# A transformer layer on eight cores: one subtraction moved past another at a tile's end, transposes and normalisations moved sooner, one weight split given to VectorE

## The chip, the cores and the metric

The kernel runs on one Trainium2 chip as one program on eight cores. Each core takes an eighth of the batch, and the cores exchange nothing. The metric is the device time of the slowest core in microseconds (us), median of three runs.

## The reference

One layer of a graph transformer over 128 graphs of 64 nodes, hidden size 512, 8 heads, feed-forward size 2048, in fp32:

```
nx = layernorm(x, ln1_g, ln1_b)
q, k, v = nx @ Wq + bq, nx @ Wk + bk, nx @ Wv + bv        # 8 heads of 64
scores = where(adj, q.k / 8, -1e9)                        # within a graph
x = x + softmax(scores) @ v @ Wo + bo
nx = layernorm(x, ln2_g, ln2_b)
return x + gelu(nx @ W1 + b1) @ W2 + b2                   # exact gelu
```

A core has 16 graphs, that is 1024 tokens, in two tiles of 512 tokens; a tile has four sub-tiles of 128 tokens (two graphs).

## The kernel before

**Precision.** Every large product is taken in three passes. An operand is cut into a high part (rounded to fp32r) and a low part (what the rounding left), and TensorE adds high by low, high by high and low by high in PSUM. So each operand costs a copy on ScalarE (`cut_hi`, `hi_zT`; VectorE for the hidden layer) and a subtraction on VectorE or GpSimd (`cut_lo`, `lo_zT`, `lo_o`). One product of 128 by 512 by 512 is 12 matmuls; the text calls it a unit.

**Normalisation.** For sub-tile m, VectorE takes mean and variance of the token rows (`row_stats`, `mean_and_variance`), GpSimd raises variance plus eps to the power -1/2 (`norm_power`, one column, tensor `rstd`), and VectorE subtracts and scales (`normalise`, tensor `z` or `z_next`). TensorE transposes the result in four matmuls with the identity (`turn`, into `ps_zT` or `ps_pT`). ScalarE scales, shifts and empties the PSUM bank (`full_zT`; for sub-tile 0 VectorE does it, `full_zT0`), ScalarE rounds (`hi_zT`), VectorE subtracts (`lo_zT`). Sub-tiles 0 to 7 belong to the first layer norm, 8 to 11 (`SUBS + 0` to `SUBS + 3`) to the second layer norm of the first tile; their transposes are the MLP's input `yT`.

**Order of the work.** There is no scheduler and no loop over tiles that a compiler unrolls: each engine has its own list of instructions, written out by hand, and takes them strictly in order; semaphores join the lists. A change in the text of one engine's block is therefore a change in that engine's order and nothing else. Two PSUM banks (`ps_unit`) take the units in turn, so a unit waits until the unit before the last is emptied.

**Stages.** (1) *V stage*: `warm_up` matmuls, then the V units of the first tile's sub-tiles, `first_v(0)` to `first_v(3)`, in three passes over the four chunks of Wv. The first one takes a pass as soon as its operand parts are there: high by high, then low token part, then low weight part (which needs all four `wv_lo` chunks: three from GpSimd, the last from VectorE, `DVE_CHUNKS`). (2) Q and K units of the first tile; between the K units the transposes of the second tile. (3) The second tile's units, woven with the attention of the first tile: `scores`, `transpose_probs`, `attend` (into `ps_o`), and `project_out`, whose operands are the attention output's parts `oT_hi` (ScalarE, `out_o`) and `oT_lo` (VectorE, `lo_o`). After each `project_out(n)` VectorE adds the residual and starts the second layer norm of that sub-tile, whose `turn` follows. This stage's last steps are called the first tile's end here: unit 9 of the second tile with `attend(3)` in it, `project_out(3)`, `turn(10)`, `scores(4)`, unit 10, unit 11 with `turn(11)` in it, `hidden(0)`. (4) The MLP's first products of tile one woven with the attention of tile two, and then the MLP's two products to the end. All DMAs of stages 1 and 2 are issued by SyncE at the start, in a fixed order.

Chunk names: V0 to V3, Q0 to Q3, K0 to K3 are the four 128-row chunks of Wv, Wq, Wk.

Of the kernel before, what the change touches and what calls it, by code (L numbers as in the profile page):

```python
# [29 lines left out]
KC = DIM // P  # L30
# [3 lines left out]
SL = 4  # L34
TOK = SL * P
TILES = GRAPHS * NODES // TOK
SUBS = TILES * SL
UNITS = 3 * KC
# [27 lines left out]
def build_program():  # L66
# [26 lines left out]
    with ctx:  # L93
# [153 lines left out]
            return [t[:, k % KC, :] for t in parts], loaded  # L247

        V_CHUNK, Q_CHUNK, K_CHUNK, O_CHUNK, W1_CHUNK, W2_CHUNK = 0, KC, 2 * KC, 3 * KC, 4 * KC, 4 * KC + FC
        DVE_CHUNKS = (V_CHUNK + KC - 1, Q_CHUNK + KC - 1)  # L250

        def await_weight(pe, k):

# [93 lines left out]
        @block.gpsimd  # L347
        def _(pool):
            pool.memset(ident[:, :], 0.0).then_inc(consts_set, 1)
            pool.memset(neg_half[:, :], -0.5).then_inc(consts_set, 1)  # L350
            pool.wait_ge(consts_set, 2)
            pool.affine_select(out=ident[:, :], in_=ident[:, :], compare_op=ALU.not_equal, fill=1.0, base=0,
                               pattern=[[-1, P]], channel_multiplier=1).then_inc(consts_set, 1)

            def norm_power(m):

                pool.wait_ge(vareps_ready, m + 1)
                pool.tensor_tensor(rstd[:, m, :], var_eps[:, m, :], neg_half[:, :], ALU.pow).then_inc(rstd_ready, 1)  # L358

            def cut_lo(k):  # L360

                (hi, lo, raw), _ = weight_chunk(k)
                pool.wait_ge(w_hi_ready, k + 1)
                pool.tensor_tensor(lo, raw, hi.bitcast(FP32), ALU.subtract).then_inc(w_ready_pool, 1)  # L364

            def add_bv(n):

                i, t = n // SL, n % SL
                pool.wait_ge(unit_out, UNITS * i + ORDER[i].index(t) + 1)
                pool.tensor_tensor(v[i][:, t, :], v[i][:, t, :], bv_row[:, :], ALU.add).then_inc(v_ready, 1)  # L370

            def add_bo(n):

                pool.wait_ge(z_ready, n + 1)
                pool.tensor_tensor(rows[:, n, :], rows[:, n, :], bo_row[:, :], ALU.add).then_inc(bo_added, 1)

            def add_b2(n):

                pool.wait_ge(z_ready, SUBS + n + 1)
                pool.tensor_tensor(rows[:, n, :], rows[:, n, :], b2_row[:, :], ALU.add).then_inc(b2_added, 1)  # L380

            norm_power(0)
            norm_power(1)
            cut_lo(V_CHUNK)
            cut_lo(V_CHUNK + 1)
            cut_lo(V_CHUNK + 2)
            norm_power(2)
            norm_power(3)
            cut_lo(Q_CHUNK)
            cut_lo(Q_CHUNK + 1)  # L390
            cut_lo(Q_CHUNK + 2)
            norm_power(4)
            cut_lo(K_CHUNK)
            norm_power(5)
            cut_lo(K_CHUNK + 1)
            cut_lo(K_CHUNK + 2)
            cut_lo(K_CHUNK + 3)
            norm_power(6)
            norm_power(7)
            pool.wait_ge(bv_loaded, 16)  # L400
            for t in range(SL):
                add_bv(t)
            for c in range(KC):
                cut_lo(O_CHUNK + c)
            pool.wait_ge(bo_loaded, 16)
            for n in range(SUBS):
                add_bo(n)
            add_bv(SL)
            norm_power(SUBS)
            norm_power(SUBS + 1)  # L410
            for k in range(KC):
                cut_lo(W1_CHUNK + k)
            norm_power(SUBS + 2)
            norm_power(SUBS + 3)
            for k in range(KC):
                cut_lo(W1_CHUNK + KC + k)
                if k < SL - 1:
                    add_bv(SL + 1 + k)
            for k in range(W1_CHUNK + 2 * KC, W1_CHUNK + FC):
                cut_lo(k)  # L420
            pool.wait_ge(b2_loaded, 16)
            for n in range(SL):
                add_b2(n)
            cut_lo(W2_CHUNK)
            cut_lo(W2_CHUNK + 1)
            for t in range(SL):
                norm_power(SUBS + SL + t)
                cut_lo(W2_CHUNK + 2 + t)
            for c in range(2 + SL, FC):
                cut_lo(W2_CHUNK + c)  # L430
            for n in range(SL, SUBS):
                add_b2(n)
# [3 lines left out]
        def _(act):  # L436
            def cut_hi(k):

                (hi, _, raw), loaded = weight_chunk(k)
                act.wait_ge(loaded, 16)  # L440
                act.activation(hi, raw, ACT.Copy).then_inc(w_hi_ready, 1)  # L441
# [86 lines left out]
            full_zT(1)  # L528
            hi_zT(1)
            out_unit(0, 0)  # L530
            cut_hi(Q_CHUNK)
            full_zT(2)
            hi_zT(2)
            out_unit(0, 1)
            full_zT(3)
            hi_zT(3)
            cut_hi(Q_CHUNK + 1)
            out_unit(0, 2)
            cut_hi(Q_CHUNK + 2)
# [22 lines left out]
            exps(1)  # L562
            out_unit(1, 4)
            for n in range(1, SL - 1):
                if n > 1:
                    full_zT(SUBS + n - 2)
                out_pT(n)
                if n > 1:
                    hi_zT(SUBS + n - 2)
                exps(n + 1)  # L570
                out_o(n)
                out_unit(1, 3 + 2 * n)
                if n > 1:
                    cut_hi(W1_CHUNK)
                    cut_hi(W1_CHUNK + 1)
                out_unit(1, 4 + 2 * n)
# [56 lines left out]
        def _(dve):  # L633
# [109 lines left out]
            row_stats(1)  # L743
            normalise(0)
            mean_and_variance(1)
            full_zT0()
            normalise(1)
            lo_zT(0)
            row_stats(2)
            mean_and_variance(2)  # L750
            cut_lo(V_CHUNK + KC - 1)
            normalise(2)
            lo_zT(1)
            row_stats(3)
            mean_and_variance(3)
            normalise(3)
            lo_zT(2)
            dve.wait_ge(cols_loaded, 16)
            dve.tensor_scalar(bq_col[:, :], bq_col[:, :], QSCALE, None, ALU.mult).then_inc(bq_scaled, 1)
            lo_zT(3)  # L760
            cut_lo(Q_CHUNK + KC - 1)

            row_stats(SL)
# [19 lines left out]
            for n in range(SL - 1):  # L783
                residual(n)
                row_stats(SUBS + n)
                mean_and_variance(SUBS + n)
                if n < SL - 2:
                    apply_mask(n + 2)
                    shift(n + 2)
                normalise(SUBS + n)  # L790
                if n:
                    lo_zT(SUBS + n - 1)
                lo_o(n + 1)
                if n < SL - 2:
                    divide(n + 2)
            residual(SL - 1)
# [45 lines left out]
        def _(pe):  # L842
# [40 lines left out]
                                    c == 0, c == KC - 1)  # L883
                ins.then_inc(unit_done, 1)

            def first_v(t, turn_next_at):


                await_bank(("unit", t))
                own = slice(t * P, (t + 1) * P)  # L890
                passes = ((0, 0), (1, 0), (0, 1)) if t == 0 else ((0, 0), (0, 1), (1, 0))
                products = [(lhs, rhs, c) for lhs, rhs in passes for c in range(KC)]
                for k, (lhs, rhs, c) in enumerate(products):
                    if k == turn_next_at:
                        turn(t + 1)
                    if k == 0:
                        pe.wait_ge(zT_hi_ready, t + 1)
                    if c == 0 and lhs == 1:
                        pe.wait_ge(zT_ready, t + 1)
                    if t == 0 and lhs == rhs:  # L900
                        pe.wait_ge(w_hi_ready, V_CHUNK + c + 1)
                    elif t == 0 and rhs == 1:
                        await_weight(pe, V_CHUNK + c)
                    ins = pe.matmul(ps_unit[t % 2][:, :], (zT_hi, zT_lo)[lhs][0][:, c, own], wv[rhs][:, c, :],  # L904
                                    start=k == 0, stop=k == len(products) - 1)
                ins.then_inc(unit_done, 1)
# [123 lines left out]
            warm_up(WARM_UP[1])  # L1030
            turn(1)
            warm_up(WARM_UP[2])
            for t, turn_next_at in enumerate((None, 4, 4, None)):
                first_v(t, turn_next_at)
            for u in range(Q0, K0):
                unit(0, u)
            for c in range(KC):
# [9 lines left out]
            project_out(0)  # L1047
            for n in range(1, SL - 1):
                transpose_probs(n)
                scores(n + 1)  # L1050
                unit(1, 3 + 2 * n)
                attend(n)
                unit(1, 4 + 2 * n)
                project_out(n)
                turn(SUBS + n - 1)
            transpose_probs(SL - 1)
            unit(1, UNITS - 3, between=lambda: attend(SL - 1), before_chunk=1)
            project_out(SL - 1)
            turn(SUBS + SL - 2)
            scores(SL)  # L1060
            unit(1, UNITS - 2)
            unit(1, UNITS - 1, between=lambda: turn(SUBS + SL - 1), before_chunk=1)

            hidden(0)
            transpose_probs(SL)
# [50 lines left out]
```

## Time and profile before

| | |
|---|---|
| time, median of 3 runs | 311.71 us (311.38 to 311.81) |
| profiled execution, its own time | 311.15 us |
| its span on the slowest core (core 1) | 309.4 us; the eight cores 305.8 to 309.4 us |
| TensorE busy | 297.9 us, 96% of the span, 1789 matmuls |
| VectorE, ScalarE, GpSimd busy | 136.7, 114.6 and 105.4 us (44%, 37%, 34%) |
| the chain that ended last | TensorE 87%, ScalarE 6%, issue 2%, VectorE 2%, DMA 1% |

The span runs from a core's first to its last instruction; the rest of the execution's time, 1.75 us on the slowest core, lies around it. A row of the timeline gives the start, the duration, the engine, the line of the kernel, the operation with its output and inputs, and in square brackets how long the engine had been idle and what released it. A matmul row starts every 0.23 us when the engine is full; its 0.39 us is the time from issue to end, so rows overlap, and paces are read from starts.

### The profile page before, as it was taken

The numbers are of one execution on the slowest core, as the hardware profiler recorded it, in microseconds if no ns is written. First come the engines' busy times: TensorE is split into PE (matmuls) and PEld (weight loads), VectorE is DVE, ScalarE is ACT, GpSimd is POOL, SyncE is SP. The second block draws the span as 40 slices with busy tenths as digits, with TensorE's granted clock in tenths as the row PEclk, the third lists the DMA queues.
The fourth block names the chain that finished last, engine by engine and source line by source line (L and its number), as shares of the span: only waits on it lengthen the run. The fifth ranks groups of instructions, "written<-read, shape, count | busy, mean of one in ns | idle before, by whom it ended". The sixth has DMA issues, their size and how long they took to land.

```text
span 309.4 us, 5105 instructions; the slowest of 8 cores (305.8 to 309.4 us)
## 1 busy us (share of the span) xinstructions
PE 297.9 (96%) x1789; PEld 242.5 (78%) x1789; DVE 136.7 (44%) x232; ACT 114.6 (37%) x224; POOL 105.4 (34%) x93
## 2 busy tenths in 40 slices
PE   7899999999996999999999999999999999999995
PEld 6767887777784868777888888888888888888884
DVE  3847613567563547562785222554331211212123
ACT  2677379233464355553953112532101010010100
POOL 2626954970061006949599313700000000000000
PEclk9999999999999899999999999999999999999999
DMA  6999100013030053050470000000030000000003
GB/s 159 283 285 223 56 3 0 0 23 117 2 127 13 0 177 96 2 136 2 140 203 0 0 2 0 1 0 2 13 124 2 0 0 0 2 0 0 2 0 137
DMA packets 9737, 18.05 MB, mean 58 GB/s; under 512 B 1000, under 2 KB 1136, under 8 KB 9712
## 3 DMA queue, kind: packets, MB, share of 16 engines
q1 hardware_dynamic: 9696, 17.71, 19.6%
q8 instruction: 15, 0.25, 0.3%
q14 instruction: 10, 0.08, 0.1%
q10 hardware_dynamic: 16, 0.00, 0.0%
HBM read 15.62 MB, written 2.10 MB: 57 GB/s over the span
## 4 chain that ended last, share of the span: by engine, by line
PE 87%; ACT 6%; issue 2%; DVE 2%; DMA 1%; POOL 0%; ACTq 0%; DVEq 0%; POOLq 0%
PE ps_unit L845 17%; PE ps_unit L847 16%; PE ps_unit L846 16%; PE ps_o L845 5%; PE ps_o L847 5%; PE ps_o L846 5%; ACT zT_full L456 3%; PE ps_unit L904 3%; PE ps_pair L845 2%; PE ps_pair L847 2%; PE ps_pT L845 2%; PE ps_pT L847 2%; PE ps_pair L846 2%; PE ps_pT L846 2%; PE ps_unit L988 2%
## 5 line engine op out<-in xcount | busy, mean ns | idle before, releaser
L729 DVE CAST h_hi<-h 128x512 fp32r<-128x512 f32 x32 | 16.2, 505 | 92.7 <-PE ps_o L847 91.2
L364 POOL TENSOR_TENSOR w_lo<-w_raw,w_hi 128x512 fp32r<-128x512 f32 x32 | 43.9, 1392 | 38.9 <-ACT w_hi L441 38.8
L515 ACT ACTIVATE h<-ps_unit,cols_sb 128x512 f32<-128x512 f32 x24 | 16.5, 690 | 107.6 <-PE ps_unit L847 101.6
L845 PE MATMUL ps_unit<-yT_lo,w_hi 128*128 128x512 f32 x120 | 47.6, 397 | 0.0
L847 PE MATMUL ps_unit<-yT_hi,w_lo 128*128 128x512 f32 x120 | 46.8, 390 | 0.0
L846 PE MATMUL ps_unit<-yT_hi,w_hi 128*128 128x512 f32 x120 | 46.7, 389 | 0.0
L731 DVE TENSOR_TENSOR h_lo<-h,h_hi 128x512 fp32r<-128x512 f32 x32 | 26.7, 833 | 3.3
L847 PEld LDWEIGHTS ps_unit<-yT_hi,w_lo 128*128 128x128 f32 x120 | 22.5, 188 | 4.8
L845 PEld LDWEIGHTS ps_unit<-yT_lo,w_hi 128*128 128x128 f32 x120 | 22.5, 188 | 4.9
L846 PEld LDWEIGHTS ps_unit<-yT_hi,w_hi 128*128 128x128 f32 x120 | 22.5, 188 | 4.5
L845 PE MATMUL ps_o<-w_lo,h_hi 128*128 128x512 f32 x64 | 24.9, 389 | 0.0
L847 PE MATMUL ps_o<-w_hi,h_lo 128*128 128x512 f32 x64 | 24.9, 389 | 0.0
L846 PE MATMUL ps_o<-w_hi,h_hi 128*128 128x512 f32 x64 | 24.9, 389 | 0.0
L358 POOL TENSOR_TENSOR rstd<-var_eps,neg_half 128x1 f32<-128x1 f32 x16 | 10.2, 642 | 38.3 <-DVE var_eps L647 38.3
L441 ACT ACTIVATE w_hi<-w_raw 128x512 fp32r<-128x512 f32 x32 | 18.8, 625 | 0.0
L845 PE MATMUL ps_unit<-wo_lo,oT_hi 128*128 128x512 f32 x32 | 13.3, 414 | 2.4 <-DVE oT_lo L707 2.4
L847 PEld LDWEIGHTS ps_o<-w_hi,h_lo 128*128 128x128 f32 x64 | 12.0, 188 | 2.6
L845 PEld LDWEIGHTS ps_o<-w_lo,h_hi 128*128 128x128 f32 x64 | 12.0, 188 | 2.5
L846 PEld LDWEIGHTS ps_o<-w_hi,h_hi 128*128 128x128 f32 x64 | 12.0, 188 | 2.5
L456 ACT ACTIVATE yT_full<-ps_zT,cols_sb 128x128 f32<-128x128 f32 x24 | 9.1, 463 | 13.1 <-PE ps_zT L917 13.1
L845 PE MATMUL ps_unit<-zT_lo,wk_hi 128*128 128x512 f32 x32 | 13.2, 413 | 0.0
L640 DVE BATCH_NORM_STATS2 stats<-rows 128x6 f32<-128x512 f32 x16 | 11.0, 690 | 4.8 <-DMA rows<-x 4.0
(123 smaller groups left out, 596.3 us busy)
## 6 DMA issues: line engine op xcount, KB each, us to landing
w_raw<-W SPq DMA_DIRECT2D x16, 256.0 KB, 4.8
w_raw<-W SPq DMA_DIRECT2D x4, 1024.0 KB, 5.4
rows<-x SPq DMA_DIRECT2D x8, 256.0 KB, 10.3
out<-rows SPq DMA_DIRECT2D x8, 256.0 KB, 2.2
wv_raw<-Wv SPq DMA_DIRECT2D x4, 256.0 KB, 6.1
wq_raw<-Wq SPq DMA_DIRECT2D x4, 256.0 KB, 11.5
wk_raw<-Wk SPq DMA_DIRECT2D x4, 256.0 KB, 12.0
wo_raw<-Wo SPq DMA_DIRECT2D x1, 1024.0 KB, 15.4
```

The lines of the kernel that those rows point to most:

```text
L358: pool.tensor_tensor(rstd[:, m, :], var_eps[:, m, :], neg_half[:, :], ALU.pow).then_inc(rstd_ready, 1)
L364: pool.tensor_tensor(lo, raw, hi.bitcast(FP32), ALU.subtract).then_inc(w_ready_pool, 1)
L441: act.activation(hi, raw, ACT.Copy).then_inc(w_hi_ready, 1)
L456: act.activation(full[:, c, :], turned(m)[:, c, :], ACT.Identity, bias=beta_col[:, c:c + 1], scale=g_col[:, c:c + 1]).then_inc(zT_full_rea ...
L515: act.activation(h[:, q % RING, :], ps_unit[BANK["hidden", q]][:, :], ACT.Gelu, bias=b1_col[:, q % FC:q % FC + 1])\
L640: dve.bn_stats(stats[:, m, :], rows[:, m % SUBS, :]).then_inc(stats_ready, 1)
L729: dve.tensor_copy(h_hi[:, q % 2, :], h[:, q % RING, :]).then_inc(h_hi_ready, 1)
L731: dve.tensor_tensor(h_lo[:, q % 2, :], h[:, q % RING, :], h_hi[:, q % 2, :].bitcast(FP32), ALU.subtract)\
L845: pe.matmul(ps, lhs_hi, rhs_lo, start=start, stop=False)
L846: pe.matmul(ps, lhs_hi, rhs_hi, start=False, stop=False)
L847: return pe.matmul(ps, lhs_lo, rhs_hi, start=False, stop=stop)
L904: ins = pe.matmul(ps_unit[t % 2][:, :], (zT_hi, zT_lo)[lhs][0][:, c, own], wv[rhs][:, c, :], start=k == 0, stop=k == len(products) - 1)
```

## The change

Nine places in five engines' lists change; what is computed does not, nor does any DMA or its place.

- VectorE, start: `normalise(1)` goes ahead of `full_zT0`; `row_stats(3)` and `normalise(2)` go ahead of the cut of V3, `normalise(3)` ahead of `lo_zT(1)`; the low part of Q1 is added.
- GpSimd, start: `norm_power(2)` goes ahead of the cut of V2; the low part of Q1 is gone.
- ScalarE, V stage: `full_zT(3)` goes ahead of emptying V unit 1, the cut of Q0 to behind `hi_zT(3)`.
- TensorE, V stage: `turn(2)` stands inside `first_v(0)` (before its eleventh product) where it stood inside `first_v(1)`, and `turn(3)` inside `first_v(1)` (before its ninth) where it stood inside `first_v(2)`.
- TensorE and ScalarE, first tile: `turn(8)` and `turn(9)` follow the next `transpose_probs` where they led it; `turn(11)` stands ahead of unit 11 where it stood behind its first chunk.
- VectorE, first tile's end: `lo_o(3)` goes ahead of `lo_zT(9)`.

VectorE's list from its eighth row, at the start of the program (`z` are the outputs of `normalise`, `zT_full` of `full_zT0`, `wv_lo` the cut of V3). Before:

```order
L663 TENSOR_SCALAR zT_full<-ps_zT,ln_cols 128x128 x4
L654 TENSOR_SCALAR z<-rows,moments,rstd 128x512
L669 TENSOR_TENSOR zT_lo<-zT_full,zT_hi 128x4x128
L640 BN_STATS stats<-rows 128x6
L645 BN_AGGR moments<-stats 128x2
L647 TENSOR_SCALAR var_eps<-moments 128x1
L674 TENSOR_TENSOR wv_lo<-wv_raw,wv_hi 128x512
L654 TENSOR_SCALAR z<-rows,moments,rstd 128x512
L669 TENSOR_TENSOR zT_lo<-zT_full,zT_hi 128x4x128
L640 BN_STATS stats<-rows 128x6
```

And in the change:

```order
L652 TENSOR_SCALAR z<-rows,moments,rstd 128x512
L661 TENSOR_SCALAR zT_full<-ps_zT,ln_cols 128x128 x4
L667 TENSOR_TENSOR zT_lo<-zT_full,zT_hi 128x4x128
L638 BN_STATS stats<-rows 128x6
L643 BN_AGGR moments<-stats 128x2
L645 TENSOR_SCALAR var_eps<-moments 128x1
L638 BN_STATS stats<-rows 128x6
L652 TENSOR_SCALAR z<-rows,moments,rstd 128x512
L643 BN_AGGR moments<-stats 128x2
L645 TENSOR_SCALAR var_eps<-moments 128x1
L672 TENSOR_TENSOR wv_lo<-wv_raw,wv_hi 128x512
```

The first `z` (sub-tile 1) has moved ahead of `zT_full`, the second `z` (sub-tile 2) ahead of `wv_lo`, and the statistics of sub-tile 3 stand ahead of both.

GpSimd's list at the same place (`rstd` is `norm_power`, each 128x512 row a cut). Before:

```order
L358 TENSOR_TENSOR rstd<-var_eps,neg_half 128x1 x2
L364 TENSOR_TENSOR wv_lo<-wv_raw,wv_hi 128x512 x3
L358 TENSOR_TENSOR rstd<-var_eps,neg_half 128x1 x2
L364 TENSOR_TENSOR wq_lo<-wq_raw,wq_hi 128x512 x3
L358 TENSOR_TENSOR rstd<-var_eps,neg_half 128x1
```

And in the change:

```order
L358 TENSOR_TENSOR rstd<-var_eps,neg_half 128x1 x2
L364 TENSOR_TENSOR wv_lo<-wv_raw,wv_hi 128x512 x2
L358 TENSOR_TENSOR rstd<-var_eps,neg_half 128x1
L364 TENSOR_TENSOR wv_lo<-wv_raw,wv_hi 128x512
L358 TENSOR_TENSOR rstd<-var_eps,neg_half 128x1
L364 TENSOR_TENSOR wq_lo<-wq_raw,wq_hi 128x512 x2
```

The third cut of Wv now stands behind `rstd` of sub-tile 2, and one cut of Wq is gone.

VectorE's list at the first tile's end (`z` is `normalise(10)`, `yT_lo` is `lo_zT(9)`, `oT_lo` is `lo_o(3)`, `rows` the residual of sub-tile 3). Before:

```order
L654 TENSOR_SCALAR z<-rows,moments,rstd 128x512
L669 TENSOR_TENSOR yT_lo<-yT_full,yT_hi 128x4x128
L707 TENSOR_TENSOR oT_lo<-ps_o,oT_hi 128x4x64 x2
L716 TENSOR_TENSOR rows<-ps_unit,rows 128x512
L640 BN_STATS stats<-rows 128x6
```

And in the change:

```order
L652 TENSOR_SCALAR z<-rows,moments,rstd 128x512
L705 TENSOR_TENSOR oT_lo<-ps_o,oT_hi 128x4x64 x2
L667 TENSOR_TENSOR yT_lo<-yT_full,yT_hi 128x4x128
L714 TENSOR_TENSOR rows<-ps_unit,rows 128x512
L638 BN_STATS stats<-rows 128x6
```

The two subtractions have changed places, and nothing else there.

The diff, without the parts that only restate these orders:

```diff
-        DVE_CHUNKS = (V_CHUNK + KC - 1, Q_CHUNK + KC - 1)
+        DVE_CHUNKS = (V_CHUNK + KC - 1, Q_CHUNK + 1, Q_CHUNK + KC - 1)
...
             out_unit(0, 0)
-            cut_hi(Q_CHUNK)
             full_zT(2)
             hi_zT(2)
+            full_zT(3)
             out_unit(0, 1)
-            full_zT(3)
             hi_zT(3)
+            cut_hi(Q_CHUNK)
             cut_hi(Q_CHUNK + 1)
...
             for n in range(1, SL - 1):
+                out_pT(n)
                 if n > 1:
                     full_zT(SUBS + n - 2)
-                out_pT(n)
-                if n > 1:
                     hi_zT(SUBS + n - 2)
...
                 normalise(SUBS + n)
-                if n:
-                    lo_zT(SUBS + n - 1)
+                if n == 1:
+                    lo_zT(SUBS)
                 lo_o(n + 1)
+                if n == 2:
+                    lo_zT(SUBS + 1)
...
                     if k == turn_next_at:
-                        turn(t + 1)
+                        turn(t + 2)
...
-            for t, turn_next_at in enumerate((None, 4, 4, None)):
-                first_v(t, turn_next_at)
+            first_v(0, 10)
+            first_v(1, 8)
+            first_v(2)
+            first_v(3)
...
             for n in range(1, SL - 1):
                 transpose_probs(n)
+                if n > 1:
+                    turn(SUBS + n - 2)
                 scores(n + 1)
                 unit(1, 3 + 2 * n)
                 attend(n)
                 unit(1, 4 + 2 * n)
                 project_out(n)
-                turn(SUBS + n - 1)
             transpose_probs(SL - 1)
+            turn(SUBS + SL - 3)
             unit(1, UNITS - 3, between=lambda: attend(SL - 1), before_chunk=1)
             project_out(SL - 1)
             turn(SUBS + SL - 2)
             scores(SL)
             unit(1, UNITS - 2)
-            unit(1, UNITS - 1, between=lambda: turn(SUBS + SL - 1), before_chunk=1)
+            turn(SUBS + SL - 1)
+            unit(1, UNITS - 1)
```

## Rows read from the trace of the kernel before

**Rows 1.** Spans and mean granted clock of two cores, from the view of all.

```profile
core 1: 309.4 us, clock 0.994
...
core 5: 307.2 us, clock 1.000
```

**Rows 2.** What TensorE waited for, core 1: total us, times, longest us.

```profile
PE ps_unit L845 <- DVE oT_lo L707: 2.4, 1, 2.4
...
PE ps_unit L904 <- ACT zT_hi L465: 1.3, 2, 0.6
...
PE ps_unit L988 <- ACT yT_hi L465: 0.5, 1, 0.5
PE ps_o L957 <- ACT probsT L489: 0.3, 1, 0.3
```

**Rows 3.** Timeline of core 1, first tile's end, all engines: start us, us, instruction.

```profile
93.64 0.55 POOL L358 TENSOR_TENSOR rstd<-var_eps,neg_half 128x1 f32<-128x1 f32 x1 [0.52 <-DVE var_eps L647]
...
94.00 0.66 ACT L495 ACTIVATE oT_hi<-ps_o 128x256 fp32r<-128x256 f32 x2 [1.15 <-PE ps_o L957]
...
94.29 0.55 DVE L654 TENSOR_SCALAR z<-rows,moments,rstd 128x512 f32<-128x512 f32 x1 [0.80 <-POOL rstd L358]
...
95.76 0.39 PE L847 MATMUL ps_unit<-wv_hi,zT_lo 128*128 128x512 f32 x1
96.16 0.63 ACT L465 ACTIVATE yT_hi<-yT_full 128x512 fp32r<-128x512 f32 x1
...
96.89 0.69 DVE L669 TENSOR_TENSOR yT_lo<-yT_full,yT_hi 128x512 fp32r<-128x512 f32 x1 [2.05 <-ACT yT_hi L465]
97.50 0.75 DVE L707 TENSOR_TENSOR oT_lo<-ps_o,oT_hi 128x256 fp32r<-128x256 f32 x2
98.55 0.47 PE L845 MATMUL ps_unit<-wo_lo,oT_hi 128*128 128x512 f32 x1 [2.41 <-DVE oT_lo L707]
...
102.97 0.60 PE L917 MATMUL ps_zT<-ident,z 128*128 128x128 f32 x4
```

**Rows 4.** Stage table, core 1, one us: busy us by engine, then PEclk, DMA.

```profile
100.00:101.00 1.00, 1.00 (x4) 0.81 (x3) 0.00 (x0) 0.00 (x0) 0.00 (x0) 0.50 0.06 16
```

**Rows 5.** The chain that ended last, one matmul after the slow stretch: start, us.

```profile
104.62 0.23 PE ps_unit L846
```

**Rows 6.** Timeline of core 1, last transpose of the first tile's end.

```profile
107.23 0.60 ACT L473 ACTIVATE v<-ps_unit 128x512 f32<-128x512 f32 x1 [1.33 <-PE ps_unit L847]
...
107.66 0.60 PE L917 MATMUL ps_zT<-ident,z 128*128 128x128 f32 x4
```

**Rows 7.** Timeline of core 1, V stage, VectorE, GpSimd and the first Q matmul.

```profile
7.14 0.55 POOL L358 TENSOR_TENSOR rstd<-var_eps,neg_half 128x1 f32<-128x1 f32 x1 [1.15 <-DVE var_eps L647]
...
8.06 1.37 DVE L663 TENSOR_SCALAR zT_full<-ps_zT,ln_cols 128x128 f32<-128x128 f32 x4 [1.06 <-PE ps_zT L917]
...
11.94 0.15 DVE L647 TENSOR_SCALAR var_eps<-moments 128x1 f32<-128x1 f32 x1
12.05 1.82 DVE L674 TENSOR_TENSOR wv_lo<-wv_raw,wv_hi 128x512 fp32r<-128x512 f32 x1
...
16.83 0.55 POOL L358 TENSOR_TENSOR rstd<-var_eps,neg_half 128x1 f32<-128x1 f32 x1 [2.55 <-DVE var_eps L647]
...
17.35 1.29 POOL L364 TENSOR_TENSOR wq_lo<-wq_raw,wq_hi 128x512 fp32r<-128x512 f32 x1
17.49 1.44 DVE L654 TENSOR_SCALAR z<-rows,moments,rstd 128x512 f32<-128x512 f32 x1 [0.80 <-POOL rstd L358]
...
26.55 0.39 PE L845 MATMUL ps_unit<-zT_lo,wq_hi 128*128 128x512 f32 x1
```

**Rows 8.** Timeline of core 5, V stage, VectorE, GpSimd and the first Q matmul.

```profile
8.20 0.55 POOL L358 TENSOR_TENSOR rstd<-var_eps,neg_half 128x1 f32<-128x1 f32 x1 [1.15 <-DVE var_eps L647]
8.71 1.27 POOL L364 TENSOR_TENSOR wv_lo<-wv_raw,wv_hi 128x512 fp32r<-128x512 f32 x1
...
12.65 0.69 DVE L674 TENSOR_TENSOR wv_lo<-wv_raw,wv_hi 128x512 fp32r<-128x512 f32 x1
...
26.09 0.39 PE L845 MATMUL ps_unit<-zT_lo,wq_hi 128*128 128x512 f32 x1
```

More of the change, by code:

```diff
@@ L385, in _ @@
             cut_lo(V_CHUNK + 1)
+            norm_power(2)
             cut_lo(V_CHUNK + 2)
-            norm_power(2)
             norm_power(3)
             cut_lo(Q_CHUNK)
-            cut_lo(Q_CHUNK + 1)
             cut_lo(Q_CHUNK + 2)
@@ L745, in _ @@
             mean_and_variance(1)
+            normalise(1)
             full_zT0()
-            normalise(1)
             lo_zT(0)
@@ L750, in _ @@
             mean_and_variance(2)
+            row_stats(3)
+            normalise(2)
+            mean_and_variance(3)
             cut_lo(V_CHUNK + KC - 1)
-            normalise(2)
+            normalise(3)
             lo_zT(1)
-            row_stats(3)
-            mean_and_variance(3)
-            normalise(3)
             lo_zT(2)
@@ L760, in _ @@
             lo_zT(3)
+            cut_lo(Q_CHUNK + 1)
             cut_lo(Q_CHUNK + KC - 1)
@@ L884, in unit, with first_v @@
                 ins.then_inc(unit_done, 1)
-            def first_v(t, turn_next_at):
+            def first_v(t, turn_next_at=None):
                 await_bank(("unit", t))
```

## The prediction

> **What bounds the kernel now.** I read the table of cores first, then what TensorE waited for, then the timeline around each wait, then the stage table for the clock. TensorE is busy 96% of the span and leads 87% of the chain, so time can only be won where it stands still or runs slow. The list of its waits is short [rows 2]: 2.4 us at the first tile's end for `oT_lo`, twice 0.6 us in the V stage for `zT_hi`, 0.5 us ahead of `hidden(0)`, 0.3 us in unit 9. The change aims at all four.
>
> Two cores give a check on what lies where. Core 1 starts its Q units at 26.55 us and core 5 at 26.09 [rows 7, 8]; their spans are 309.4 and 307.2 [rows 1]. From the first Q matmul to the end that is 282.85 us on core 1 and 281.1 on core 5. The difference, 1.75 us, is a stretch of core 1 at the lower clock, below; core 5 has none, its granted clock is 1.000. So a core's span is the start of its Q units, plus 281.1, plus 1.7 if its clock fell. I work out both parts for both cores and take the slower one, since the time is that of the slowest core.
>
> **First tile's end.** Unit 9's last matmul starts at 95.76 and ends at 96.15. `project_out(3)` starts at 98.55, after 2.41 us of idle, because VectorE stood at `yT_lo`: that waits for `yT_hi`, which ScalarE ends at 96.79, and only then comes `oT_lo`, although `oT_hi` was there at 94.66 [rows 3]. In the change `oT_lo` follows `normalise(10)`, which ends at 94.84 (that one waits for `rstd`, done at 94.19, and is not moved). It takes 0.75, so 95.59, and 0.30 more until TensorE sees it (97.50 + 0.75 to 98.55): 95.89. Meanwhile TensorE comes sooner as well: with `transpose_probs(3)` ahead of `turn(9)`, the copy of `probsT` starts 0.44 earlier and the 0.3 us of [rows 2] go, so unit 9 ends at 95.81. What is late next is `oT_lo` itself, by 0.08 us. `project_out(3)` starts 98.55 - 95.89 = 2.66 us sooner. `yT_lo`, now second, is needed only by `hidden(0)`, some 10 us later, so what it waits for is hidden; behind it on VectorE stands the residual of sub-tile 3, which needs `project_out(3)`, later still.
>
> The clock: TensorE idled those 2.41 us, and after it the granted clock is 0.50, the lower level of 1.2 GHz [rows 4]. The twelve matmuls of `project_out(3)` took 102.97 - 98.55 = 4.42 us; at the pace of 0.23 of [rows 5] they take 2.76. That is 1.66 us on core 1, which agrees with the 1.75 above, and nothing on core 5. I take it that without the idle there is no fall: whole -1.66; the other end is 0, where it falls all the same.
>
> `hidden(0)`: `turn(11)` moves three matmuls ahead, 0.69 us. ScalarE, however, takes V unit 10 at 107.23 for 0.60 us before it can read the transpose, so `full_zT(11)` starts 0.5 sooner, not 0.69 [rows 6]. That covers the 0.5 us wait [rows 2] and leaves about nothing: -0.5 (between 0 and -0.5). `turn(8)` now delays `full_zT(8)` by one copy of `probsT`; `yT` of that sub-tile is needed 25 us later.
>
> Sum of the tile's end: core 1, -2.66 - 1.66 - 0.5 = -4.8; core 5, -2.66 - 0.5 = -3.2.
>
> **V stage.** Both waits of 0.6 us go, since each transpose stands a unit sooner. But `first_v(0)`'s last pass now waits for more: V2 and V3's low parts stand behind `norm_power(2)`, `normalise(2)` and the statistics of sub-tile 3. I follow that chain.
>
> One row decides it. `normalise(3)` has its `rstd` at 17.38, but takes 1.44 us beside GpSimd's cut of Q0 (17.35 to 18.64) and ends at 18.93, 1.55 after its `rstd` and 0.29 after the cut [rows 7]. Alone it takes 0.55 [rows 3]. So a `normalise` that meets a running cut ends 0.29 us after that cut. The change makes two such meetings: `normalise(2)` meets V2, which GpSimd takes straight after `rstd` of sub-tile 2; and `normalise(1)`, which was behind `full_zT0`, meets V0 on cores where V0 follows `rstd` of sub-tile 1 at once.
>
> The Trainium skill, SBUF — State Buffer, Who interferes with whom, speaks against this part of the change in the same way: VectorE and GpSimd have a pair of ports in common, an instruction that needs it holds it to its end, and whoever starts second waits. By that rule `normalise(1)` and `normalise(2)` are the ones that wait here and the time is the 306.8 below; were there no such lock, it would be the 306.0 of the first rival or less.
>
> Core 1: `rstd` of sub-tile 1 at 7.69, V0 not yet begun, so `normalise(1)` ends at 7.69 + 0.11 + 0.55 = 8.35 and `full_zT0` starts at about 8.26 (8.06 before). From its start to the variance of sub-tile 2 it was 12.09 - 8.06 = 4.03 us [rows 7], through ScalarE's rounding, `lo_zT(0)` and the statistics; that order is the same, so 12.29. `norm_power(2)` follows after 0.16 + 0.55: 13.00. `normalise(2)` ends 1.55 later: 14.55. Variance of sub-tile 3, 0.34 (estimate from the same steps of sub-tile 1); the cut of V3, 0.69 when nothing is in its way [rows 8], 1.82 when a cut is [rows 7]; GpSimd then has only a one-column power, so 0.69. TensorE sees it 0.15 later and has one matmul left, 0.23: `first_v(0)` ends at 15.96. After it 36 matmuls at 0.23 and one `turn` of 0.4 give 8.7: Q starts at 24.65, against 26.55. -1.9.
>
> Core 5: `rstd` of sub-tile 1 at 8.75, V0 from 8.71 to 9.98 [rows 8]. `normalise(1)` ends at 9.98 + 0.29 = 10.27, `full_zT0` starts at 10.18; the same steps give 14.21, 14.92, 16.47, 17.88, and Q starts at 26.58 against 26.09. +0.5. The V stage's gain is spent there: the transposes no longer wait, the first unit does.
>
> What I cost at nothing: Q1 on VectorE. The part is needed 0.7 us after Q starts and, by the durations above, is done about 1.5 us ahead; GpSimd has one cut of 1.29 us less ahead of the K chunks. Without that cover it costs up to 1.82 - 0.69 = 1.1 us. The cut of Q0, moved behind `hi_zT(3)`, has about as much air. No moved step issues a DMA, and SyncE's queue is untouched.
>
> **Sum.** Core 1: 309.4 - 4.8 - 1.9 = 302.7. Core 5: 307.2 - 3.2 + 0.5 = 304.5, the slower. The span of the slowest core goes from 309.4 to 304.5, -4.9. The profiled execution took 311.15, 1.75 around its span, so 306.25; it lies 0.56 below the median of 311.71. From the median: 306.8.
>
> **Rivals.**
>
> *No meeting on the late core.* If core 5's `normalise(1)` goes ahead of V0, it ends at 8.75 + 0.66 = 9.41, 0.86 sooner, and so does everything to Q: 306.0. For it: the two start within 0.15 us. Against: GpSimd goes on 0.04 us before `rstd`'s row ends [rows 8], VectorE 0.11 after it. If other cores come out faster too, 305.2.
>
> *The clock falls in the V stage.* TensorE would idle on core 5 ahead of `turn(1)`, ahead of `first_v(0)` and in its last pass, by my times 1.2, 1.2 and 1.4 us. The tile's end shows what a fall costs after 2.41 us of idle: 1.66 us [rows 3, 4]. One such fall behind `first_v(0)` gives 308.4; one that ends before it hides under the chain.
>
> *The wait at the tile's end takes another name.* If `normalise(10)` or its `rstd` comes late, `oT_lo` stays behind it. With half of 2.66 left and the clock falling as before, the gain is 1.3 + 0.5 on core 1 plus its V stage: about 308 to 309.5. Against it: `rstd` ended 0.1 us before `normalise(10)` on an idle GpSimd [rows 3].
>
> *Slower.* One mechanism could eat it all: the lower clock through the rest of the V stage, because TensorE has less to do there than before until V3's low part comes. At 0.43 us a matmul for 0.23, 25 of the 36 matmuls behind `first_v(0)` would have to run at the lower level to lose 5 us; with all 36 it is 7.2 us more, about 314.0. Against it: the one fall seen here ended within 102.97 - 98.55 us.
>
> **How the numbers follow.** Forecast 0.52 (305.9 to 307.7), first rival 0.20 (305.2 to 306.0), clock in the V stage 0.17 (307.7 to 308.6), another name at the tile's end 0.06, slower 0.03, a gain under 0.2% 0.02. The range that holds 8 in 10 is 305.2 to 308.6; outside it lie a little of the first rival and the last three. About 0.2%, 0.6 us, is what a measurement of this kernel can tell from no change. So faster 0.95, same 0.02, slower 0.03.
>
> **What would show it.** Right: `project_out(3)` starts without a wait of over 0.2 us and the clock stays at 1.00 from 95 to 105; `hidden(0)` waits under 0.1; `zT_hi` holds no V unit; `normalise(2)` takes about 1.4 us and `first_v(0)` ends between 16 and 18. Wrong: `normalise(1)` and `normalise(2)` at 0.55 us on the late cores (then it is faster), a granted clock of 0.50 between 10 and 25, or Q units that wait for Q1's low part.

## The result and the profile after

The change takes 306.16 us (median of 4 runs, 305.86 to 306.85) against 311.54 us for the kernel before in the same comparison (310.76 to 311.81). The ratio is 0.983, 95% interval 0.981 to 0.986. The forecast was 306.8, inside 305.2 to 308.6. All times here leave out executions in which a die was disturbed, which happens to every kernel.

The profiled execution took 305.96 us. The view of all cores shows a slowest span of 304.2 us instead of 309.4 and no core's mean clock under 0.998 (0.989 before); cores 1 and 5 answer [rows 1]:

```profile
core 0: 304.1 us, clock 1.000
core 1: 302.8 us, clock 1.000
...
core 3: 304.2 us, clock 1.000
...
core 5: 303.2 us, clock 1.000
```

What TensorE waited for on core 1 (total us, times, longest us) answers [rows 2]:

```profile
PE ps_zT L918 <- DVE z L652: 1.4, 2, 0.9
PE ps_unit L905 <- ACT zT_hi L464: 1.0, 1, 1.0
PE ps_pT L918 <- DVE z L652: 0.4, 1, 0.4
```

The 2.4 us for `oT_lo`, the 0.5 for `yT_hi` and the 0.3 for `probsT` are gone. The two waits of 0.6 for `zT_hi` between V units are gone too, but one of 1.0 now stands ahead of the first V unit, and the 0.9 in the first line is new as well: it is `turn(2)`, inside that unit, waiting for `normalise(2)`.

The timeline of core 1 at the first tile's end, all engines, answers [rows 3]:

```profile
91.88 0.66 ACT L494 ACTIVATE oT_hi<-ps_o 128x256 fp32r<-128x256 f32 x2 [1.19 <-PE ps_o L958]
91.91 0.55 POOL L358 TENSOR_TENSOR rstd<-var_eps,neg_half 128x1 f32<-128x1 f32 x1 [0.51 <-DVE var_eps L645]
...
92.56 0.55 DVE L652 TENSOR_SCALAR z<-rows,moments,rstd 128x512 f32<-128x512 f32 x1 [0.80 <-POOL rstd L358]
...
93.03 0.75 DVE L705 TENSOR_TENSOR oT_lo<-ps_o,oT_hi 128x256 fp32r<-128x256 f32 x2
...
93.63 0.39 PE L848 MATMUL ps_unit<-wv_hi,zT_lo 128*128 128x512 f32 x1
...
94.03 0.63 ACT L464 ACTIVATE yT_hi<-yT_full 128x512 fp32r<-128x512 f32 x1
94.03 0.47 PE L846 MATMUL ps_unit<-wo_lo,oT_hi 128*128 128x512 f32 x1
...
94.76 0.69 DVE L667 TENSOR_TENSOR yT_lo<-yT_full,yT_hi 128x512 fp32r<-128x512 f32 x1 [0.98 <-ACT yT_hi L464]
```

`oT_lo` now follows `z` and is ready at 93.78, when unit 9's last matmul has just been issued; `project_out(3)` starts 0.40 us after that matmul instead of 2.79. VectorE still stands 0.98 us for `yT_hi`, but with nothing behind it that TensorE needs. The table by stretches of core 1 (the columns of [rows 4]) has the clock at full speed (2.4 GHz) where it stood at the lower of its two levels:

```profile
100.00:101.00 1.00, 1.00 (x6) 0.73 (x5) 0.94 (x2) 0.00 (x0) 0.00 (x0) 1.00 0.00 0
```

The V stage of core 1, timeline of GpSimd, VectorE and TensorE, answers [rows 7]:

```profile
7.38 0.55 POOL L358 TENSOR_TENSOR rstd<-var_eps,neg_half 128x1 f32<-128x1 f32 x1 [1.15 <-DVE var_eps L645]
8.03 0.55 DVE L652 TENSOR_SCALAR z<-rows,moments,rstd 128x512 f32<-128x512 f32 x1 [0.80 <-POOL rstd L358]
8.43 1.27 POOL L364 TENSOR_TENSOR wv_lo<-wv_raw,wv_hi 128x512 fp32r<-128x512 f32 x1 [0.51 <-ACT wv_hi L440]
...
10.83 1.93 PE L905 MATMUL ps_unit<-wv_hi,zT_hi 128*128 128x512 f32 x4 [1.03 <-ACT zT_hi L464]
...
13.18 1.29 POOL L364 TENSOR_TENSOR wv_lo<-wv_raw,wv_hi 128x512 fp32r<-128x512 f32 x1
13.32 1.43 DVE L652 TENSOR_SCALAR z<-rows,moments,rstd 128x512 f32<-128x512 f32 x1 [0.16 <-POOL rstd L358]
...
15.05 0.69 DVE L672 TENSOR_TENSOR wv_lo<-wv_raw,wv_hi 128x512 fp32r<-128x512 f32 x1
...
16.20 1.09 PE L905 MATMUL ps_unit<-wv_hi,zT_hi 128*128 128x512 f32 x4
...
24.87 0.39 PE L846 MATMUL ps_unit<-zT_lo,wq_hi 128*128 128x512 f32 x1
```

`normalise(1)` is done before V0's cut has cost it anything (0.55 us); `normalise(2)` meets V2's cut, takes 1.43 and ends at 14.75, 0.28 after that cut. On core 0, one of the two slowest, the first one meets its cut as well:

```profile
7.80 0.55 POOL L358 TENSOR_TENSOR rstd<-var_eps,neg_half 128x1 f32<-128x1 f32 x1 [1.15 <-ACT wv_hi L440]
8.32 1.27 POOL L364 TENSOR_TENSOR wv_lo<-wv_raw,wv_hi 128x512 fp32r<-128x512 f32 x1
8.46 1.41 DVE L652 TENSOR_SCALAR z<-rows,moments,rstd 128x512 f32<-128x512 f32 x1 [0.80 <-POOL rstd L358]
...
26.14 0.39 PE L846 MATMUL ps_unit<-zT_lo,wq_hi 128*128 128x512 f32 x1
```

### The profile page after: what moved, and what is told of

Same layout as the page of the kernel before. It is cut to its first block, busy times and chain, and to the rows that moved or that the text cites. A ratio compares the mean times of both kernels' runs of the same rounds, so it can differ in the third digit from the quotient of the medians.

```text
span 304.2 us, 5105 instructions; the slowest of 8 cores (302.5 to 304.2 us)
## 1 busy us (share of the span) xinstructions
PE 295.7 (97%) x1789; PEld 240.4 (79%) x1789; DVE 138.1 (45%) x233; ACT 114.2 (38%) x224; POOL 104.1 (34%) x92
## 3 DMA queue, kind: packets, MB, share of 16 engines
q1 hardware_dynamic: 9696, 17.71, 19.4%
## 4 chain that ended last, share of the span: by engine, by line
PE 89%; ACT 3%; issue 2%; DVE 2%; DMA 1%; POOL 1%; DVEq 0%; ACTq 0%; POOLq 0%
PE ps_unit L846 17%; PE ps_unit L848 16%; PE ps_unit L847 16%; PE ps_o L846 5%; PE ps_o L848 5%; PE ps_o L847 5%; PE ps_unit L905 3%; PE ps_pair L846 2%; PE ps_pT L846 2%; PE ps_pair L847 2%; PE ps_pair L848 2%; PE ps_pT L848 2%; PE ps_pT L847 2%; ACT zT_full L455 2%; PE ps_unit L989 2%
## 5 line engine op out<-in xcount | busy, mean ns | idle before, releaser
L729 DVE TENSOR_TENSOR h_lo<-h,h_hi 128x512 fp32r<-128x512 f32 x32 | 25.9, 811 | 3.3
L440 ACT ACTIVATE w_hi<-w_raw 128x512 fp32r<-128x512 f32 x32 | 18.8, 625 | 0.0
L846 PE MATMUL ps_unit<-zT_lo,wq_hi 128*128 128x512 f32 x32 | 12.8, 400 | 0.2 <-ACT v L472 0.2
L846 PE MATMUL ps_pair<-w_lo,h_hi 128*128 128x512 f32 x32 | 12.8, 400 | 0.0
```

Of the source, the lines that this page charges most:

```text
L729: dve.tensor_tensor(h_lo[:, q % 2, :], h[:, q % RING, :], h_hi[:, q % 2, :].bitcast(FP32), ALU.subtract)\
L846: pe.matmul(ps, lhs_hi, rhs_lo, start=start, stop=False)
```

## The experiments

Two intervals make cores and executions comparable, since the arrival of x differs from one execution to the next: A, from the start of `normalise(0)` to the first Q matmul, and B, from the first Q matmul to the end of the span. Both come from timeline rows like those above.

### One part alone, one part undone

**The swap alone** (e1): the kernel before with one edit.

```diff
-                if n:
-                    lo_zT(SUBS + n - 1)
+                if n == 1:
+                    lo_zT(SUBS)
                 lo_o(n + 1)
+                if n == 2:
+                    lo_zT(SUBS + 1)
```

> The kernel before with one edit: oT_lo in front of yT_lo at the first tile's end. My theory (the wait for oT_lo and the fall of the clock behind it are both caused by that order): project_out(3) starts 2.4 us sooner and no core shows a granted clock of 0.50 near 100 us, so 2.4 + 1.7 us on the cores that had fallen: 307.4 us, most of the change's 5.4. Rival (the clock falls for another reason, for instance the waits of the V stage or the load on the die): the wait goes, the fall stays, 309.1 us. Rival (another wait takes its place, the normalisation's): less than 1 us.

Measured: 307.13 us, ratio 0.986 (0.984 to 0.987). Core 0's waits and the row at `hidden(0)` show what the swap leaves standing:

```profile
PE ps_unit L990 <- ACT yT_hi L465: 0.5, 1, 0.5
PE ps_o L959 <- ACT probsT L489: 0.3, 1, 0.3
```

So this one exchange brings 4.3 us of the 5.4.

**The swap undone** (e2): the change without that edit.

```diff
-                if n == 1:
-                    lo_zT(SUBS)
+                if n:
+                    lo_zT(SUBS + n - 1)
                 lo_o(n + 1)
-                if n == 2:
-                    lo_zT(SUBS + 1)
```

> The changed kernel with that one pair turned back (yT_lo in front of oT_lo). My theory: the 2.4 us wait is back on every core and the clock falls behind it again on most, so 306.2 + 2.4 + 1.7 = 310.3 us. Rival (with the transposes moved, the copy and the rounding come earlier and the old order no longer hurts): under 307.5 us.

Measured: 310.11 us, ratio 0.996 (0.994 to 0.997). On core 4 `project_out(3)` waits again, and the clock falls behind it (a timeline row and a row of the stage table):

```profile
97.11 0.47 PE L844 MATMUL ps_unit<-wo_lo,oT_hi 128*128 128x512 f32 x1 [2.35 <-DVE oT_lo L705]
```

```profile
100.00:101.00 1.00, 1.00 (x4) 0.78 (x3) 0.00 (x0) 0.00 (x0) 0.00 (x0) 0.50 0.00 0
```

**The V stage undone** (e3): the change, with VectorE's, GpSimd's, ScalarE's and TensorE's V stage as before.

```diff
-            first_v(0, 10)
-            first_v(1, 8)
...
+            for t, turn_next_at in enumerate((None, 4, 4, None)):
+                first_v(t, turn_next_at)
```

> The changed kernel with the V stage of before (all edits of the start undone, Q1's low part on GpSimd again; the first tile's end as in the change). My theory (the V stage's gain is spent on the late cores, where a normalisation meets a cut): the late cores start Q at 26.7 where the change has 26.1, so 0.3 to 0.6 us more than the change, 306.7 us. Rival (the V stage earns what its two waits of 0.6 us cost): 1.2 us more or above, 307.4 us or later. Rival (it costs): under 306.0 us.

Measured: 306.56 us (306.17 to 307.86), ratio 0.985 (0.983 to 0.987). That cannot be told from the change (306.16, and 306.74 in e8 below); nor could an effect of 0.5 us be seen in so few executions of each.

**The V stage alone** (e6): the kernel before with the V-stage part alone.

```diff
-        DVE_CHUNKS = (V_CHUNK + KC - 1, Q_CHUNK + KC - 1)
+        DVE_CHUNKS = (V_CHUNK + KC - 1, Q_CHUNK + 1, Q_CHUNK + KC - 1)
...
-            for t, turn_next_at in enumerate((None, 4, 4, None)):
-                first_v(t, turn_next_at)
+            first_v(0, 10)
+            first_v(1, 8)
```

> The kernel before with the V stage's edits alone. My theory: the late cores start Q 0.3 to 0.6 us sooner, everything behind is as before with its wait of 2.4 us and its clock: 311.0 us. Rival (the waits of 0.6 us are earned): 310.3 us or less. Rival (meetings with the cuts make it slower): over 311.8 us.

Measured: 310.93 us, ratio 0.998 (0.997 to 0.999), 12 runs.

**The turns alone** (e7): the kernel before with `turn(8)` to `turn(11)` and the copy of `probsT` in the new order.

```diff
                 transpose_probs(n)
+                if n > 1:
+                    turn(SUBS + n - 2)
...
-                turn(SUBS + n - 1)
```

> The kernel before with one part of the change alone: the order at the first tile's end of the turns of the second tile's subtiles and of ScalarE's copy of probsT ahead of the turn's; oT_lo stays behind yT_lo and the V stage is as before. Theory (0.3 from the wait for probsT and 0.5 from the last turn out of hidden(0)'s way, and nothing on oT_lo): 310.6 to 310.9 against 311.5, a ratio of 0.997 to 0.998. Rival (both are hidden behind the wait for oT_lo, which is unchanged): 311.5 within 0.3.

Measured: 310.14 us (309.86 to 310.57), ratio 0.996 (0.995 to 0.998). The gain is there, not hidden by the unchanged wait for `oT_lo`; the median lies 0.5 under what I had written. In the profile core 7, whose clock did not fall, has B = 305.1 - 24.86 = 280.2 us against 281.1 before on core 5: -0.9, close to the 0.8 expected. The rest of the median is not explained by a row. Alone, the three parts bring 4.3, 0.5 and 1.4 us, 6.2 together, where the change brings 5.4 and, in the comparison of e8, 4.8; what of this is arrival and what is overlap stays open.

Interval B on cores without a fall of the clock, split at the start of `project_out(3)`; the last column is the step from there to the first matmul of `hidden(0)`:

| kernel, core | first Q matmul | `project_out(3)` | to it | from it to the end | from it to `hidden(0)` |
|---|---|---|---|---|---|
| before, 5 | 26.09 | 97.88 | 71.8 | 209.3 | 10.7 |
| turns alone, 7 | 24.86 | 96.37 | 71.5 | 208.7 | 10.1 |
| swap alone, 0 | 26.70 | 96.10 | 69.4 | 209.2 | 10.6 |
| change, 0 | 26.14 | 95.23 | 69.1 | 208.9 | 10.1 |
| swap undone, 0 | 26.43 | 97.92 | 71.5 | 208.7 | 10.1 |

The swap takes 2.4 us from the first part, the turns 0.3 from the first and 0.5 to 0.6 from the step to `hidden(0)`. To the end of the span the turns show 0.3 to 0.6, since what follows the last matmul differs by some tenths from core to core. With a fall, core 4 of the swap undone needs 108.76 - 97.11 = 11.65 us to `hidden(0)`: 1.55 more.

The clock, counted in the stage tables of the profiled executions: in the four kernels without the swap (before, e2, e6, e7) 20 of 32 cores show the lower level for some 3 to 4 us between 96 and 103, every time behind the 2.3 to 2.4 us of waiting. In the eight kernels and repeats that have the swap, 0 of 64. This holds for the tile's end alone: in the V stage, between 9 and 17, cores fell with the swap and without it (below).

### The two meetings in the V stage

**V0's cut waits** (e4): GpSimd starts it only when `normalise(1)` is done.

```diff
             norm_power(1)
+            pool.wait_ge(z_ready, 2)
             cut_lo(V_CHUNK)
```

> The changed kernel with one wait more: GpSimd starts the cut of V's chunk 0 only when VectorE has normalised the second subtile, so that this normalise never runs against the cut. Theory (the meeting costs the late cores time): normalise(1) takes 0.55 us on every core instead of 1.41 on the late ones, the second turn comes 0.86 sooner there, and the span of a late core falls by 0.6 to 0.9; the time is 305.4 (304.9 to 305.9). Rival (the meeting is free because what follows has slack, or because the cut that now waits hands the time back through V's chunks 0 and 1): the time stays at 306.2 within 0.3, and the wait in front of the first unit of V only changes its name. A third case, chunk 0's cut becomes the last thing that TensorE needs: 306.6 to 307.

Measured: 305.36 us (304.99 to 305.52), ratio 0.981 (0.979 to 0.982). On core 5, whose x came late in this execution, the timeline shows:

```profile
8.13 0.55 POOL L358 TENSOR_TENSOR rstd<-var_eps,neg_half 128x1 f32<-128x1 f32 x1 [1.15 <-DVE var_eps L646]
8.79 0.55 DVE L653 TENSOR_SCALAR z<-rows,moments,rstd 128x512 f32<-128x512 f32 x1 [0.80 <-POOL rstd L358]
9.54 1.26 POOL L364 TENSOR_TENSOR wv_lo<-wv_raw,wv_hi 128x512 fp32r<-128x512 f32 x1 [0.86 <-DVE z L653]
```

`normalise(1)` takes 0.55 us on all eight cores, and V0 starts 0.75 us after it begins without anyone missing it.

**V2 on VectorE too** (e5): V2 and V3 are cut one after the other on VectorE ahead of `normalise(2)`; both turns go into the second V unit.

```diff
-        DVE_CHUNKS = (V_CHUNK + KC - 1, Q_CHUNK + 1, Q_CHUNK + KC - 1)
+        DVE_CHUNKS = (V_CHUNK + 2, V_CHUNK + KC - 1, Q_CHUNK + 1, Q_CHUNK + KC - 1)
...
+            pool.wait_ge(z_ready, 2)
...
-            row_stats(3)
+            cut_lo(V_CHUNK + 2)
+            cut_lo(V_CHUNK + KC - 1)
             normalise(2)
...
-            first_v(0, 10)
-            first_v(1, 8)
+            first_v(0)
+            first_v(1, {2: 2, 11: 3})
```

> The changed kernel, the wait of the last run's kind in front of V's chunk 0, and V's chunk 2 cut on VectorE too, ahead of chunk 3 and of normalise(2), so that no normalise of the V stage runs against a cut of GpSimd; the turns of subtiles 2 and 3 move into the second unit of V. Theory (the meetings of normalise with GpSimd's cuts bind the end of V's first unit): normalise(2) takes 0.55 instead of 1.43, chunk 2 takes 0.7 to 1.4 on VectorE, V's first unit ends 1.1 to 1.8 us sooner, Q starts as much sooner and 0.9 more on the late cores: 304.0 (303.5 to 305.0). Rival (TensorE is then bound by its own work and by the turns): Q starts within 0.3 of the changed kernel's, and the time is 306.0 to 306.3. If the low parts come too late on VectorE, or the granted clock falls: over 306.5.

Measured: 304.19 us (304.02 to 304.52), ratio 0.977 (0.976 to 0.979). This version beats both kernels: the kernel before by 7.4 us and the change by 2.5 (306.74 in the same comparison, e8 below). On core 5, which got its x last, the timeline shows:

```profile
13.43 1.29 DVE L672 TENSOR_TENSOR wv_lo<-wv_raw,wv_hi 128x512 fp32r<-128x512 f32 x2
...
14.64 0.54 DVE L652 TENSOR_SCALAR z<-rows,moments,rstd 128x512 f32<-128x512 f32 x1
...
24.62 0.39 PE L847 MATMUL ps_unit<-zT_lo,wq_hi 128*128 128x512 f32 x1
```

Two cuts on VectorE take 1.29 us together when GpSimd is not cutting. From the start of V2's cut to the end of the last of V2, V3 and `normalise(2)` it is 15.18 - 13.43 = 1.75 us, against 15.74 - 13.18 = 2.56 on core 1 of the change. But this run changes more than the meeting: `normalise(2)` and the statistics of sub-tile 3 no longer stand ahead of the cut of V3, and no `turn` stands inside the first V unit. What it gains over e4 belongs to the whole rearrangement; what the second meeting costs by itself was not measured.

**V2 on VectorE without the wait** (e10): that version less one line.

```diff
             norm_power(1)
-            pool.wait_ge(z_ready, 2)
             cut_lo(V_CHUNK)
```

> The version with V's chunk 2 on VectorE, but without GpSimd's wait in front of chunk 0. Theory (the two meetings of a normalise with a cut cost apart, and add): normalise(2) takes 0.55 everywhere, normalise(1) 1.41 again on the late cores; from the start of normalise(0) to the first Q matmul 17.3 us where it does not meet the cut and 18.15 where it does, and the time is 304.6 to 305.2, against 304.2 with both meetings gone and 305.4 with only the first one gone. Rival (one meeting hides the other, since chunk 0 in the old place lets chunks 0 and 1 come sooner): 304.2 within 0.3 with no level of 18.15.

Measured: 305.83 us (305.33 to 306.16), ratio 0.982 (0.981 to 0.984), slower than I expected. The levels of A are there: 17.3 to 17.6 us on the cores without the meeting, 18.15 and 18.17 on two with it (6 and 5). But core 3, the slowest, has A = 26.37 - 7.07 = 19.3. Its stage table (columns of [rows 4]) shows why:

```profile
9.00:10.00 1.00, 0.06 (x1) 0.00 (x0) 1.00 (x1) 0.00 (x0) 0.89 (x1) 0.82 1.24 346
...
14.00:15.00 1.00, 1.00 (x4) 0.81 (x4) 1.00 (x3) 1.00 (x4) 0.86 (x2) 0.50 1.05 391
```

TensorE idled for 1.27 us ahead of the first turn and for 1.26 ahead of the second, in which the granted clock fell to the lower level; it was back only between 16 and 17, and 1.15 us are lost against core 6. Core 2, low from 12 to 16, lost 1.5. On core 5 the level was back by 14 and nothing was lost. So the meeting costs its 0.86, and with the shorter chain a fall of the clock is not always hidden. In the other executions of this run the slowest core has a mean clock of 0.992 or 0.993; in e5 no core of any execution is under 0.997.

**Interval A** of all eight cores, in the profiled execution of each ("before" is the first kernel's run alone):

| kernel | A, `normalise(1)` alone | A, it meets V0's cut |
|---|---|---|
| before (V-stage order of before) | 18.7 to 20.5 | not applicable |
| change | 18.5, 18.5, 18.9 | 19.4 on five cores |
| change, second comparison | 18.5 to 18.9 on five | 19.4, 19.4, 19.5 |
| V0's cut waits | 18.5 to 18.8 on eight | none |
| V2 on VectorE too | 17.3 to 17.6 on seven, 18.0 | none |
| V2 on VectorE, no wait | 17.3 to 17.6, 18.8 (low clock) | 18.15, 18.17, 19.3 (low clock) |

The experiments that have either order too widen this. With the V stage of before (before, e1, e3, e7) A is 18.7 to 21.2, 19.6 on average; with that of the change (change, e2, e6, e8) 18.5 to 20.2, 19.2 on average. The 20.2 is core 4 of e6: its Wv came late, and `lo_zT(0)` took 1.34 us beside V0's cut.

### Smaller questions

**The change once more** (e8), beside e4, e5 and e7 on the same chip.

> The changed kernel once more, on the same chip and beside the same runs of the kernel before as the three others of this comparison: 306.2 within 0.4, so that these can be set against it rather than against a figure of another comparison.

Measured: 306.26, 306.28, 307.20 and 307.49 us, median 306.74, ratio 0.985 (0.983 to 0.987). In the profiled execution (307.20) it was the arrival of x that made core 5 the slowest; a row of the cores and two of its timeline:

```profile
core 5: 305.4 us, clock 0.998
```

```profile
9.45 1.41 DVE L652 TENSOR_SCALAR z<-rows,moments,rstd 128x512 f32<-128x512 f32 x1 [0.80 <-POOL rstd L358]
...
27.26 0.39 PE L846 MATMUL ps_unit<-zT_lo,wq_hi 128*128 128x512 f32 x1
```

Its `normalise(0)` starts at 7.75, a microsecond after the latest of the first execution (6.76), and B is 305.4 - 27.26 = 278.1 as there. In the three other executions the slowest core has a mean clock of 0.987 or 0.992, and there is no profile of them; that the arrival makes the whole spread is not shown.

**Q1 back on GpSimd** (e9), in its old place in the list.

```diff
             cut_lo(Q_CHUNK)
+            cut_lo(Q_CHUNK + 1)
             cut_lo(Q_CHUNK + 2)
...
             lo_zT(3)
-            cut_lo(Q_CHUNK + 1)
```

> The changed kernel with Q1's low part back on GpSimd, between Q0 and Q2. Theory (VectorE's cut of Q1 lies under cover and gains nothing either): on core 1 of the changed kernel GpSimd's cut of Q0 ends at 23.55; 1.29 us for Q1 and as much for Q2 end at 24.85 and 26.15, and TensorE reads them at 26.00 and 26.68. No wait, and the time is the changed kernel's within 0.4 (306.2 to 307.0). Rival (the move is what keeps the Q units fed): a wait for a low part of Wq in the first Q unit, 0.3 to 1.1 us more, so 306.9 to 307.8.

Measured: 306.57 us (306.42 to 306.76), ratio 0.985 (0.983 to 0.986): the change's time. TensorE's waits on core 0 name the cut, though:

```profile
PE ps_unit L846 <- POOL wq_lo L364: 0.2, 1, 0.2
```

The timeline shows that more is lost than the row of the waits says:

```profile
25.57 0.39 PE L848 MATMUL ps_unit<-zT_hi,wq_lo 128*128 128x512 f32 x1
26.20 0.47 PE L846 MATMUL ps_unit<-zT_lo,wq_hi 128*128 128x512 f32 x1 [0.25 <-POOL wq_lo L364]
```

That step is 0.63 us where the pace is 0.23, and from the first Q matmul to `project_out(3)` core 0 needs 94.06 - 24.44 = 69.6 us against 69.1 in the change; the other cores are alike. The part that comes late is Q2, now the third cut in GpSimd's row, which ends at 26.06; TensorE waits for a chunk ahead of that chunk's first matmul, two matmuls before it reads the low part. So the expected "no wait" was wrong, and the move saves TensorE 0.5 us, which these times do not show.

## Why the prediction was right, and where it was not

**The sum held in both of its parts.** B was to be 281.1 - 3.2 = 277.9 us; it is 304.1 - 26.14 = 278.0 on core 0 and 277.9 on core 1, where before the clock had fallen. That it fits to 0.1 is in part luck, as two small errors cancel: up to the end of the last matmul it is 303.65 - 26.09 = 277.6 us on core 5 of before and 300.33 - 26.14 = 274.2 on core 0 of the change, a gain of 3.4 and not 3.2, and what follows the last matmul took 0.2 longer. A, worked out by following the chain on VectorE, was 24.65 - 6.10 = 18.55 us for a core whose `normalise(1)` goes free and 26.58 - 7.16 = 19.42 for one where it meets V0's cut; the starts of `normalise(0)` are those of before. Measured: 18.53 on core 1, 19.38 to 19.43 on the five cores with the meeting. The end of the first V unit, 15.96 - 6.10 = 9.86 behind `normalise(0)`, came at 16.20 - 6.34 = 9.86.

**The tile's end, term by term.** The 2.66 us up to `project_out(3)`: 71.8 to 69.1 on cores without a fall, -2.7. The 1.66 for the clock: no fall with the swap, and 1.55 more where the swap is undone and the clock falls; the 2.76 that I set against the slow twelve matmuls was too short, on core 1 of the change they take 96.89 - 94.03 = 2.86. The 0.5 at `hidden(0)`: 0.5 to 0.6, no wait there now, and the swap alone keeps it. That `oT_lo` would itself be late by 0.08 us was near the mark: the step from unit 9's last matmul is 0.40 us, 0.17 over the pace.

**The meeting of `normalise` with a cut.** Predicted to end 0.29 us after the cut, it ends 0.28 after it, and takes 1.41 to 1.43 us instead of 0.55. e4 and e5 take away one and then the other: both times `normalise` falls to 0.55. That the first meeting costs time and not only busy time is shown by e4 (306.7 to 305.4) and by the two levels of A, in the change and in e10. For the second it is argued: the 304.2 of e5 holds the rest of its rearrangement too. Part of what the first one costs may be clock: with it, TensorE idles 1.25 us ahead of `turn(1)` on cores 2 and 4 of the change, against 0.40 on core 1 without it, and a mean clock of 0.994 or less stands in the lists at 17 of 64 cores of the change and 13 of 40 of e10, with GpSimd's wait at 3 of 32 (e4) and 0 of 32 (e5). The rule cited from the Trainium skill, SBUF — State Buffer, Who interferes with whom (whoever starts second waits to the end of the other), agrees with the trace in both directions: on core 5 of the change `normalise(1)` came first, and V0's cut behind it took 1.46 us instead of 1.27. In neither case does the second lose its whole overlap, though: 0.88 of 1.15 us there (1.43 against 0.55) and 0.19 of 0.34 here.

**What missed.** First, the slowest core. I took the arrivals of x as they were before, with core 5 late. In the profiled execution of the change x reached core 5 a microsecond sooner (`normalise(0)` at 6.12 instead of 7.16), cores 0 and 3 had the longest spans, and the first Q matmul there came at 26.14 and 26.10, not 26.58. The slowest span was 304.2 instead of 304.5, half of the 0.6 us between forecast and median; the other half is the distance of the profiled execution from the median, 0.56 before and 0.20 now. So it was luck that an early core 5 and a profiled execution near the median moved the time by no more than 0.6. In the execution of e8 with core 5 late the time was 307.20. An arrival is a property of an execution, and the forecast should have taken a spread of it.

Second, "`zT_hi` holds no V unit" was named as a sign that the step is right, and it failed: the first V unit waits 1.0 us for it on core 1. The working had the idle time there (1.2 us, in the rival on the clock), but the sign did not.

Third, Q1 on VectorE was costed at nothing. Its cover was as said (on core 1 done at 24.10 and waited for at 25.55), but GpSimd is relieved too, so that Q2 comes in time, and that is worth the 0.5 us of e9.

**The rivals.** *No meeting*: three cores of the change (1, 5, 6) have it so, but neither 0 nor 3; forced by e4 it gives 305.4, inside what the rival named. *The clock falls in the V stage*: no core of the change shows the lower level in its two profiled executions; of its six others, five list a mean clock of 0.994 or less, 17 of 48 cores in all, without a profile that would say where. With the same V stage the fall is in traces: core 7 of e2 and cores 2 and 5 of e6 had the lower level for some 4 us between 9 and 16, and A = 19.4 as on the cores beside them. In e4 core 3 had it from 10 to 13 and A = 18.5 all the same. Nor do slow matmuls ahead of the V units count: on core 0 of the change `turn(0)` takes 1.08 us, on core 2 it takes 0.63, and A is 19.4 on both. In e10, with a shorter chain on VectorE, the fall set the time. So the rival is real, and by these runs its cover is the chain. *Another name at the tile's end* and *slower* left no trace.

**Where the V stage's gain went.** On average A fell from 19.3 us before to 19.1, over all runs with either order from 19.6 to 19.2, and on the cores with the meeting it is 19.4. That agrees with the 0.5 us of this part alone (e6), and e3 cannot tell so little. The transposes moved sooner, but the first meeting takes 0.86 back on the cores that have it (e4: 18.6 on average), and the order around the second another 1.2 (e5: 17.4).

## What to carry to other kernels

Price a removed stall with the slow stretch behind it: here 2.4 us of waiting and 1.6 us of lower clock went with one exchange of two subtractions. Before an operation moves up an engine's list, look at what the other engine of the pair does at that moment: in these runs a 0.55 us normalisation that started just behind a cut took 0.86 us longer, and putting one cut behind it and the other, in a new order, on the same engine brought 2.5 us where the move itself had brought 0.5. Where the slowest of several cores sets the time, measure intervals from an event that each core shows, and treat the arrival of the input as a spread.

## What the runs showed of the hardware that was not expected

The same wait does not always bring the clock down: behind 2.3 to 2.4 us of idling 20 of 32 cores fell to the lower level and 12 did not, in the same executions. And TensorE's lower level can cost nothing: from 10 to 13 on core 3 of e4 it left A at 18.5 us, as on the others.
